# Graph layer with a residual layernorm: row 7 instead of row 10 as the last panel of the last step

### Which function is being tuned?

```python
def reference(x, adj, lambda_):            # x: 8192 x 128, adj: 8192 x 8192, float32
    lambda_max = 1.0 + relu(lambda_)
    alpha = (2.0 * lambda_max - 2.0) / lambda_max
    beta = 2.0 / lambda_max
    Ak = alpha * eye(8192) + beta * adj
    d = Ak.sum(axis=1) ** -0.5             # 0 where infinite
    A = d[:, None] * Ak * d[None, :]
    z = x + A @ x
    return (z - mean(z)) / sqrt(var(z) + 1e-5)      # along each row of 128
```

### What was edited?

In the sort of the last step's panels a key is put ahead, so that row 7 comes behind all others. The order of the panels becomes 5, 6, 11 to 15, 0 to 4, 8, 9, 10, 7. Row 7 has four blocks left in the last step (c = 12 to 15), row 10 has two (c = 14, 15). Loads, slots, banks and the choice of plain or split halves follow from the order.

```diff
+LAST_FINAL = 7
...
         if row == np_:
-            again.sort(key=lambda x: (x.r not in FIRST_FINAL, x.r < np_ - RESIDENT, x.r))
+            again.sort(key=lambda x: (x.r not in FIRST_FINAL, x.r == LAST_FINAL, x.r < np_ - RESIDENT, x.r))
```

### Where does the old version spend its time?

The page is one execution under the profiler, slowest core; times in us unless marked ns, Lnnn a source line. Parts: engine busy times, 40 slices in busy tenths (PEclk is TensorE's granted clock), DMA queues, the critical chain, the costliest instruction groups (busy, mean ns, idle before and its releaser), DMA issues.

```text
span 935.0 us, 8776 instructions
## 1 busy us (share of the span) xinstructions
PE 819.5 (88%) x2756; PEld 506.8 (54%) x2756; DVE 633.4 (68%) x930; ACT 501.6 (54%) x618; POOL 109.9 (12%) x119
## 2 busy tenths in 40 slices
PE   0077797798798898999999999999999999999995
PEld 0033242243354464555656657576867777777774
DVE  0421521521644566574979899997979999999997
ACT  6353043033063280626363737378888777689872
POOL 2000000000000000000000000001010131335533
PEclk9999999999999999999999999999999999999998
DMA  8999999999999999999999999999999999998961
GB/s 361 421 421 421 422 420 422 420 420 421 422 418 421 422 420 421 420 421 421 422 420 420 408 422 411 423 381 422 418 421 420 421 418 418 405 396 306 373 243 45
DMA packets 56492, 372.82 MB, mean 399 GB/s; under 512 B 6400, under 2 KB 6400, under 8 KB 12544
## 3 DMA queue, kind: packets, MB, share of 16 engines
q1 hardware_dynamic: 56448, 372.27, 97.0%
HBM read 368.05 MB, written 4.19 MB: 398 GB/s over the span
## 4 chain that ended last, share of the span: by engine, by line
PE 49%; DMA 29%; DVE 15%; issue 3%; ACT 2%; SPq 1%; POOL 1%; POOLq 0%; DVEq 0%; ACTq 0%
DMA slot<-adj_dram 25%; PE prod L658 14%; DVE slot_r L757 9%; PE resident L658 8%; PE prod L671 6%; PE prod L673 6%; PE prod L675 6%; DMA slot<-flat_dram 4%; PE resident L671 3%; PE resident L673 3%; PE resident L675 3%; DVE acc L765 1%; DVE slot L839 1%; SPq L614 1%; DVE part L845 1%
## 5 line engine op out<-in xcount | busy, mean ns | idle before, releaser
L974 ACT ACTIVATE hi<-slot 128x1024 fp32r<-128x1024 f32 x218 | 221.9, 1050 | 165.2 <-DMA slot<-adj_dram 128.1
L757 DVE TENSOR_TENSOR slot_r<-slot,hi 128x1024 fp32r<-128x1024 f32 x218 | 260.1, 1226 | 59.0 <-ACT hi L974 58.4
L658 PE MATMUL prod<-slot,y 128*128 128x512 f32 x568 | 257.9, 600 | 28.3 <-DMA slot<-adj_dram 24.7
L983 ACT ACTIVATE slot<-slot 128x2048 f32<-128x2048 f32 (+3 forms) x122 | 172.2, 1413 | 154.1 <-DMA slot<-flat_dram 154.0
L658 PEld LDWEIGHTS prod<-slot,y 128*128 128x128 f32 x568 | 106.9, 191 | 158.0 <-issue 151.0
L765 DVE TENSOR_TENSOR acc<-acc,prod 128x512 f32<-128x512 f32 x151 | 101.5, 680 | 98.1 <-PE prod L658 94.2
L658 PE MATMUL resident<-slot,y 128*128 128x512 f32 x320 | 145.8, 596 | 21.0 <-DMA slot<-adj_dram 21.0
L673 PE MATMUL prod<-slot_r,y_hi 128*128 128x512 f32 x340 | 135.0, 397 | 0.0
L671 PE MATMUL prod<-hi,y_hi 128*128 128x512 f32 x288 | 124.9, 434 | 1.6 <-DVE slot_r L757 0.9
L675 PE MATMUL prod<-hi,y_lo 128*128 128x512 f32 x288 | 112.8, 392 | 0.0
L658 PEld LDWEIGHTS resident<-slot,y 128*128 128x128 f32 x320 | 58.7, 190 | 92.7 <-issue 91.2
(11 more groups left out here) (94 smaller groups left out, 756.5 us busy)
## 6 DMA issues: line engine op xcount, KB each, us to landing
slot<-adj_dram SPq DMA_DIRECT2D x256, 1024.0 KB, 15.1
slot<-flat_dram SPq DMA_DIRECT2D x87, 1024.0 KB, 13.7
y<-x_dram SPq DMA_DIRECT2D x16, 256.0 KB, 7.4
slot<-x_dram SPq DMA_DIRECT2D x16, 256.0 KB, 11.0
out_dram<-slot SPq DMA_DIRECT2D x16, 256.0 KB, 9.1
lam_sb<-lam_dram SPq DMA_DIRECT2D x1, 0.5 KB, 2.8
```

Of the source, the lines that this page charges most:

```text
L658: mm = pe.matmul(bank(x), y[:, p, k * D:(k + 1) * D], slots[b.slot][:, k * W:(k + 1) * W], start=(begins and done == 1), stop=(last and do ...
L757: nc.vector.tensor_tensor(slots_r[b.slot][:, cols], slots[b.slot][:, cols], hi_part(n, F32), ALU.subtract).then_inc(lo_ready, 1)
L974: nc.scalar.activation(hi_part(n), slots[b.slot][:, h * HALF:(h + 1) * HALF], ACT.Copy).then_inc(hi_ready, 1)
L983: ins = nc.scalar.activation(part_of, part_of, ACT.Copy, accum_out=flat_sum[:, b.r % 2, k, j:j + 1])
```

### What were the times without the change?

| what | value |
|---|---|
| time, median of 3 runs | 936.7 us (936.48 to 937.16) |
| the profiled execution | 936.84 us, its span 935.0 us |
| TensorE matmul busy | 819.5 us (88%) |
| VectorE busy | 633.4 us (68%) |
| ScalarE busy | 501.6 us (54%) |
| DMA | 372.82 MB, mean 399 GB/s |

### What did the forecast say?

TensorE and VectorE are full together up to the last products, so only the tail gains: 1.95 us from the earlier last gather plus 0.35 us for the transpose, 2.3 us in all, giving 934.4 us, range 933.1 to 936.3.

### Did it help?

Change in run time: -0.24%.

| | before | after |
|---|---|---|
| time, median of 12 runs | 936.9 us (936.48 to 937.39) | 934.63 us (934.42 to 934.86) |
| ratio | 1 | 0.9976 (95% interval 0.9968 to 0.9983) |
| span of the profiled execution | 935.0 us | 932.8 us |

A forecast was written before the change was run, and what follows sets the result against it.

The forecast's parts named there:

- the panel ahead would be out of the way: Kernel's end: row 10 gathered and transposed two blocks before the end, its statistics directly on VectorE's last remainder, beside TensorE's last product.
- VectorE holds the last gather, from about 923.9: Tail: last remainder ends near 921.55, statistics of 2.36 us follow, last gather starts about 923.9, not 925.84: 1.95 us less.
- The slower case: Planner splits one half or block more, VectorE gets 2.3 us more ahead of the last product: about 937.1 us; slower: 0.10.
- The last transpose: TensorE's tail: 1.13 us behind an idle 3.11 us; a shorter gap gives back part of 0.5 us, 0.35 us added.

### Why was the prediction right, and where it was not?

**The main cause.** In the last step VectorE adds each panel's finished product into its accumulator (the gather); then TensorE transposes the panel, and VectorE takes its statistics. Before the change the last panel's gather on VectorE stood behind two things that had nothing to do with it: an idle 1.99 us, until the panel ahead was transposed, and that panel's statistics of 2.36 us. The program puts a transpose two blocks behind its panel's end and the statistics four, and the last panel (row 10) had only two blocks, so both came behind the last product. With the four blocks of row 7 last, transpose and statistics fall beside the last products, and the last gather starts at 923.94 instead of 925.84 us: 1.90 us of the 2.27 gained. That this is the cause was shown from both sides. With transpose and statistics put back behind the last product, while the new order and its choice of halves stayed, the kernel took 936.57 us, as before (936.81). With the old order and only the last gather put ahead of those statistics, it took 935.21 us.

In the trace before, the gather of a product that was ready near 923 us started only at 925.84, behind the statistics that stand ahead of it in VectorE's program. The Trainium skill (PSUM — Partial Sum Buffer, section "Engine vs sequencer instructions") says that the queues of ScalarE, VectorE and GpSimd are "strict FIFO", and the trace agrees.

**The forecast that the panel ahead would be out of the way** held: its statistics end at 922.91, before the last product.

**The step "VectorE holds the last gather, from about 923.9" failed**, though the start came at 923.94. Two errors cancelled, so that this number was right by luck.
- On VectorE the forecast kept the number of split halves (half blocks whose product needs a remainder made on VectorE; a plain half needs none). The planner left one more half plain, a remainder of 1.14 us less, so VectorE's last remainder ended at 920.56 instead of the forecast 921.55, and it was free at 922.91.
- On TensorE the forecast took the old end of the last product, 923. It ended at 923.84, because what left the tail went in front of it: the transpose (0.47 us where it runs without a wait), a wait for that panel's gather, since VectorE did another panel's statistics first, and 0.32 us for the plain half, from the 1.71 and 1.395 us that the planner counts for a plain and a split half (the trace before has 1.72 us for a plain half's four matmuls, and 0.23 us for each of a split half's six). The wait shows as 0.50 us idle and costs 0.34: from the last matmul ahead of the transpose to the first behind it 1.04 us (916.75 to 917.79) passed, against 0.70 (916.44 to 917.14) in a run in which VectorE took that gather ahead of those statistics. The three come to 1.13 us, of which some 0.9 show at the end, since TensorE came to this place 0.29 us earlier than before (916.75, where the kernel before was there at 917.04).

With that gather put ahead of the statistics the wait went, and the last gather came 0.64 us earlier, at 923.30, 0.31 of it because TensorE was ahead of the other trace anyway (916.44 against 916.75). In both, VectorE stood idle until TensorE's last product (for 1.03 and 0.67 us), so TensorE held the last gather.

**The plain half** (one remainder fewer on VectorE) was the nearest other explanation. With that half split again the time was 934.95 us: 0.3 us of 2.27, not the cause.

**The slower case**, one half or block more to split, did not come about: the planner's count went the other way, from 290 to 289.

**The last transpose** was forecast to give back 0.35 us by a shorter idle gap. In size it came: 0.75 us instead of 1.13, 0.38 us. The reason given is not borne out. With the transpose and statistics of the panel ahead put back behind the last product, TensorE idled the same 3.11 us, and the last transpose took 0.75 us at full clock. So the gap's length alone did not set it. Nor did every execution of the kernel before pay it: 7 of 29 have a mean granted clock of 0.997, which leaves, as an estimate from it, at most 6.5 us at half clock, while from the last transpose to the end of the span it is 8.4 us, and in the trace the clock stayed at half to the end once it had fallen. These 7 took 936.54 us at the median, the other 22 took 936.83. How many of the 22 paid it is open.

In sum, in the traces the last gather starts 1.90 us earlier, and the way from it to the last normalising is 0.35 us shorter (5.29 instead of 5.64), by the transpose. That makes 2.25 us, by which the last normalising starts earlier (929.23 instead of 931.48), beside 2.27 in the medians.

### What carries over to other kernels?

When work is put into an engine's program a fixed number of steps behind its cause, look at what the last element leaves behind the end: if it is shorter than that lag, the finishing of the element ahead queues up in front of its own. Put an element that is long enough last, or, for seven tenths of the gain here (1.6 of 2.3 us), let the instruction on the final chain go first in the engine's order. And price moved work on both engines: what leaves the tail of one may stand in front of the other's last instruction.

### What did the runs show of the hardware?

TensorE's clock can differ behind the same idle time. Two stretches of the kernel before and two of the kernel in which the transpose of the panel ahead was put back behind the last product, the columns being the stretch and its length, busy time of TensorE, its weight loads, VectorE, ScalarE and GpSimd, then the granted clock as a share of full speed, DMA share and GB/s:

```profile
923.50:926.50 3.00, 0.00 (x0) 0.00 (x0) 2.93 (x13) 0.38 (x1) 0.42 (x3) 0.89 0.23 87
926.50:928.00 1.50, 1.13 (x4) 0.73 (x4) 0.28 (x2) 0.25 (x1) 1.14 (x2) 0.50 0.00 0
```

```profile
923.50:926.50 3.00, 0.00 (x0) 0.00 (x0) 2.93 (x13) 0.00 (x0) 0.41 (x3) 1.00 0.00 0
926.50:928.00 1.50, 0.75 (x4) 0.56 (x4) 0.66 (x3) 0.25 (x1) 1.14 (x2) 1.00 0.00 0
```

In both, TensorE did nothing from 923.5 to 926.5 us. In the first the granted clock had fallen to 0.50 (1.2 GHz) when the four transposes came, and they took 1.13 us; in the second it was still 1.00 (2.4 GHz), and they took 0.75. The Trainium skill (TensorE: Matmul & The Clock Gate, Part 1) says that the gate follows how busy TensorE has been of late, and that one kernel can come out differently from run to run. The fall after idling agrees with the first, and the two traces do not contradict the second; they are of two kernels.
